# Folding the time-step stage of a state-space mixer into its stage of groups

## The chip, the cores and the metric

One core of a Trainium2 chip runs the whole program in one launch. The metric is the device time of that launch in microseconds, and lower is better.

## The reference, cut to what matters

Two decoder layers on 2 x 256 tokens of width 512, in float32. The change is in the second layer's mixer, which in the reference is this:

```python
H, P, N, G, K, I = 64, 64, 128, 8, 4, 4096          # B, L = 2, 256
proj = einsum('bld,pd->blp', hidden_states, in_proj_w)
gate, hbc, dt = proj[..., :I], proj[..., I:I + CONV_DIM], proj[..., -H:]
conv = conv_bias + sum over k < K of pad(hbc)[:, k:k + L, :] * conv_weight[:, k]
x, Bm, Cm = split(silu(conv))                        # heads x 64, groups x 128, groups x 128
dt_p = softplus(dt + dt_bias)
dA = exp(dt_p * -exp(A_log))
state = state * dA_t + (dt_p * x)_t (outer) B_t      # over time
y = state . C_t + x * D
y = rmsnorm_by_group(y) * norm_weight * silu(gate)
out = einsum('bli,di->bld', y, out_proj_w)
```

The recurrence is computed in closed form: the weight from time s to time t is exp(cum_t - cum_s), cum being the running sum of dt_p * A.

## The kernel before

The mixer runs in two stages, each a block of its own in which the five engines run their own streams, and a block starts when all engines have left the one ahead. The first, `mixer_steps`, splits the step weights on GpSimd, projects the steps on TensorE, takes softplus and the running sum, cuts the sum into three bf16 parts on VectorE, and sends these through DRAM to the rows `cum_rows` (the decay rows), from which a matmul can broadcast any head's row. While that goes on, TensorE projects the first three tiles of group 0 (READY = 3) into PSUM, and GpSimd splits weight tiles 6 to 8 into a high and a low part. The second stage, `mixer_groups`, goes through 8 groups: six tiles x, B and C are projected, ScalarE and VectorE apply the four taps of the convolution, the heads' decays are broadcast by TensorE and raised by ScalarE (`exps`), four gate tiles follow, and then the products, which are multiplied by the decays on VectorE. In group 0 the lists AFTER_FIRST and MIDWAY_FIRST say how many heads are broadcast behind, and in the middle of, each tile. The first broadcast waits for the decay rows. GpSimd works through the weight splits of the next group meanwhile.

Of the kernel before, what the change touches and what calls it, by code (L numbers as in the profile page):

```python
# [561 lines left out]
def layer0(nc, m, ps, tables, s):  # L562
    with ExitStack() as c:
# [77 lines left out]
        s.win_hi, s.wout_hi = at_end("mx_win_hi", [P, NT1, KD, P]), at_end("mx_wout_hi", [P, CT, D])  # L641
        lora(nc, m, ps, s)
# [106 lines left out]
def start_mixer_splits(pool, m, s):  # L749
    for j in range(EARLY):  # L750
        pool.wait_ge(s.ld_win[j], 16)
        split_tile(pool, m, s, 0, j)


def mixer_steps(nc, m, ps, s):

    H, W = H1, T
    with ExitStack() as c:
        sem = lambda n: c.enter_context(nc.semaphore(f"dt_{n}"))
        sb = lambda n, sh, dt=F32: c.enter_context(nc.sbuf_tensor(f"dt_{n}", sh, dt))  # L760
        raw, mag, e, ln, dt, dA, cum, r1, r2 = (sb(n, [H, W]) for n in ("raw", "mag", "e", "ln", "dt", "dA", "cum", "r1", "r2"))
        part, A, one = sb("part", [H, 3, W], BF16), sb("A", [H, 1]), sb("one", [H, S])
        projected, raw_ready, mag_ready, e_ready, ln_ready, dt_ready = (
            sem("projected"), sem("raw_ready"), sem("mag_ready"), sem("e_ready"), sem("ln_ready"), sem("dt_ready"))
        A_ready, nA_ready, dA_ready, cum_ready, parted, one_ready = (
            sem("A_ready"), sem("nA_ready"), sem("dA_ready"), sem("cum_ready"), sem("parted"), sem("one_ready"))
        turned, zeroed, stored = sem("turned"), sem("zeroed"), sem("stored")
        wdt_hi, wdt_cut, wdt_split = sb("wdt_hi", [P, KD, H1], F32R), sem("wdt_cut"), sem("wdt_split")
        block = c.enter_context(nc.Block())

        @block.tensor
        def _(pe):
            pe.wait_ge(m.ld_dt, 80)
            pe.wait_ge(wdt_split, 1)
            split_products(pe, ps[0:H, 4], [(wdt_hi[:, k], s.wdt_rest[:, k], m.xT_hi[:, k], m.xT_rest[:, k])
                                            for k in range(KD)]).then_inc(projected, 1)

            for j in range(READY):
                pe.wait_ge(s.win_split, j + 1)
                split_products(pe, ps[:, j], [(s.win_hi[:, j, k], s.win_rest[:, j, k], m.xT_hi[:, k], m.xT_rest[:, k])  # L780
                                              for k in range(KD)])
            pe.wait_ge(dt_ready, 1)
            for i in range(TT):
                last = pe.transpose(ps[:, 5, i * H:(i + 1) * H], dt[:, i * P:(i + 1) * P], m.ident[0:H, 0:H])
            last.then_inc(turned, 1)
            pe.wait_ge(cum_ready, B)
            for i in range(TT):
                last = pe.transpose(ps[:, 6, i * H:(i + 1) * H], cum[:, i * P:(i + 1) * P], m.ident[0:H, 0:H])
            last.then_inc(turned, 1)

        @block.scalar
        def _(act):
            act.wait_ge(m.ld_dt, 80)
            act.activation(A[:], s.alog[:], ACT.Exp).then_inc(A_ready, 1)

            act.wait_ge(raw_ready, 1)
            act.activation(mag[:], raw[:], ACT.Abs).then_inc(mag_ready, 1)
            act.wait_ge(mag_ready, 1)
            act.activation(e[:], mag[:], ACT.Exp, scale=-1.0).then_inc(e_ready, 1)
            act.wait_ge(e_ready, 1)  # L800
            act.activation(ln[:], e[:], ACT.Ln, bias=1.0).then_inc(ln_ready, 1)
            act.wait_ge(turned, 1)
            act.activation(s.dt_tok[:].rearrange("p i h -> p (i h)"), ps[:, 5, 0:TT * H], ACT.Copy)
            act.wait_ge(turned, 2)
            act.activation(s.ncum_tok[:].rearrange("p i h -> p (i h)"), ps[:, 6, 0:TT * H], ACT.Copy, scale=-1.0)

        @block.vector
        def _(dve):
            dve.wait_ge(m.ld_dt, 80)
            dve.memset(one[:], 1.0).then_inc(one_ready, 1)  # L810
            dve.wait_ge(A_ready, 1)
            dve.tensor_scalar(A[:], A[:], -1.0, None, ALU.mult).then_inc(nA_ready, 1)
            dve.wait_ge(projected, 1)
            dve.tensor_scalar(raw[:], ps[0:H, 4], s.dtb[:], None, ALU.add).then_inc(raw_ready, 1)
            dve.wait_ge(ln_ready, 1)
            dve.scalar_tensor_tensor(out=dt[:], in0=raw[:], scalar=0.0, in1=ln[:], op0=ALU.max, op1=ALU.add).then_inc(dt_ready, 1)
            dve.wait_ge(dt_ready, 1)
            dve.wait_ge(nA_ready, 1)

            dve.tensor_scalar(dA[:], dt[:], A[:], LEAST_LOG, ALU.mult, ALU.max).then_inc(dA_ready, 1)  # L820
            dve.wait_ge(dA_ready, 1)
            dve.wait_ge(one_ready, 1)
            for b in range(B):
                w = slice(b * S, (b + 1) * S)
                dve.tensor_tensor_scan(cum[:, w], one[:], dA[:, w], 0.0, ALU.mult, ALU.add).then_inc(cum_ready, 1)
            dve.wait_ge(cum_ready, B)

            dve.tensor_copy(part[:, 0], cum[:]).then_inc(parted, 1)
            dve.wait_ge(parted, 1)
            dve.tensor_tensor(r1[:], cum[:], part[:, 0], ALU.subtract).then_inc(parted, 1)  # L830
            dve.wait_ge(parted, 2)
            dve.tensor_copy(part[:, 1], r1[:]).then_inc(parted, 1)
            dve.wait_ge(parted, 3)
            dve.tensor_tensor(r2[:], r1[:], part[:, 1], ALU.subtract).then_inc(parted, 1)
            dve.wait_ge(parted, 4)
            dve.tensor_copy(part[:, 2], r2[:]).then_inc(parted, 1)
            dve.tensor_copy(s.sel[:], s.selrow[:])

            dve.tensor_copy(s.cum_rows[64:P].rearrange("p g b t -> p (g b) t"),
                            s.before[64:P].unsqueeze(1).to_broadcast([64, G1 * B, REACH]))  # L840

        @block.gpsimd
        def _(pool):
            pool.wait_ge(m.ld_dt, 80)
            split(pool, m, s.wdt[:].rearrange("p k n -> p (k n)"), wdt_hi[:].rearrange("p k n -> p (k n)"), s.wdt_rest[:].rearrange("p k n -> p (k n)"), wdt_cut, wdt_split, 0)
            pool.memset(s.cum_rows[0:64], 0.0).then_inc(zeroed, 1)

            for j in range(EARLY, EARLY + 3):
                pool.wait_ge(s.ld_win[j], 16)
                split_tile(pool, m, s, 0, j)  # L850

        @block.sync
        def _(sp):
            sp.wait_ge(zeroed, 1)
            sp.wait_ge(parted, 5)

            for q in range(3):
                sp.dma_start(s.parts_dram[q].rearrange("h g t -> g h t"), part[:, q]).then_inc(stored, 16)
            sp.wait_ge(stored, 48)
            parts = s.parts_dram.rearrange("q h g (b t) -> (q h) (g b) t", b=B)  # L860
            for w, at in ((slice(0, S), slice(0, S)), (slice(S, REACH), slice(P, S))):
                sp.dma_start(s.cum_rows[0:3 * HPG].rearrange("p g b t -> p (g b) t")[:, :, w], parts[:, :, at]).then_inc(s.spread, 16)


def mixer_groups(nc, m, ps, s, tables):
# [11 lines left out]
    AFTER_FIRST, MIDWAY_FIRST = [0, 1, 1, 2, 2, 2], [0, 0, 0, 1, 1, 1]  # L877
    with ExitStack() as c:
        sem = lambda n: c.enter_context(nc.semaphore(f"mx_{n}"))
        sb = lambda n, sh, dt=F32: c.enter_context(nc.sbuf_tensor(f"mx_{n}", sh, dt))  # L880
        xc = sb("xc", [P, NX, T])
        decay = sb("decay", [P, HPG, B, REACH])
        cb = sb("cb", [P, B, REACH])
# [23 lines left out]
        def _(sp):  # L907
            def turn(g, first):
                for j in range(NX):
                    sp.wait_ge(x_ready, g * NX + j + 1)  # L910
                    load_tile(sp, g + 1, j)
                for j in range(CT):
                    sp.wait_ge(gate_ready, g * CT + j + 1)
                    load_tile(sp, g + 1, NX + j)
                if not first:
                    sp.wait_ge(out_ready, g * TT)
                    load_wout(sp, g)
# [7 lines left out]
        def _(pe):  # L925
# [9 lines left out]
            def broadcast_cum(g, hh, first):  # L935

                if first and hh == 0:
                    pe.wait_ge(s.spread, 32)
                for b in range(B):
# [42 lines left out]
            def turn(g, first):  # L982
                after, mid = (AFTER_FIRST, MIDWAY_FIRST) if first else (AFTER, MIDWAY)
                hh = 0
                for j in range(NX):
# [6 lines left out]
                    if first and j < READY:  # L992
                        pe.sem_inc(x_ready, 1)
                    else:
# [48 lines left out]

            turn(0, True)
# [6 lines left out]
        def _(pool):  # L1051
# [16 lines left out]

            pool.wait_ge(s.ld_win[NT1 - 1], 16)
# [9 lines left out]
        def _(act):  # L1079
# [9 lines left out]

            def turn(g, first):  # L1090
                def tap0(j):
                    act.wait_ge(x_ready, g * NX + j + 1)
# [1050 lines left out]
```

## Time and profile before

| what | value |
|---|---|
| time, median of 3 runs | 1367.52 us (1365.23 to 1367.83) |
| the profiled execution's time; its span | 1364.88 us; 1363.1 us |
| TensorE busy | 1206.0 us, 88% of the span |
| VectorE busy | 855.4 us, 63% |
| GpSimd busy | 728.6 us, 53% |
| ScalarE busy | 681.8 us, 50% |
| stage of time steps in the span | from about 245.2 us |
| its two split instructions on GpSimd | 0.61 and 0.72 us, from 245.20 us |
| first instruction of the stage of groups | 269.16 us |
| last broadcast of a head's decay in group 0 | 286.65 us |
| products of group 0 begin, behind three gate tiles | 295.41 us |
| first broadcast of group 1 | 319.63 us |

The positions are in microseconds from the start of the span. Busy times are sums over the whole program. The mixer fills about the stretch from 245 to 730 us; the rest belongs to the other stages, which the change does not touch.

### The profile page before, as it was taken

To read this page: it belongs to the slowest core of one execution; us is meant where nothing else is said; L and a number is where in the kernel's file an instruction comes from. 1 tells how busy PE (TensorE), PEld (TensorE's weight loads), DVE (VectorE), ACT (ScalarE), POOL (GpSimd) and SP (SyncE) were. 2 spreads that over 40 slices of the span, in tenths; PEclk is the share of its full clock that TensorE was granted. 3 is DMA by queue.
4 is the path that set the end of the run, shared out by engine and by line. 5 is a ranking of instruction groups with operands and counts; after the bars stand their busy time and mean duration, and the time that the engine had idled before them with its cause. 6 is when DMAs were issued, how large, how long until landed. Compare 5 with 4: busy or idle time off the path is not lost. (4 is left out here: it accounts for less than half of the span.)

```text
span 1363.1 us, 20189 instructions
## 1 busy us (share of the span) xinstructions
PE 1206.0 (88%) x6044; PEld 890.2 (65%) x6044; DVE 855.4 (63%) x1532; ACT 681.8 (50%) x1451; POOL 728.6 (53%) x613
## 2 busy tenths in 40 slices
PE   7899867598999999999965999999999999999834
PEld 4455434366777777777753777777777777877624
DVE  2677363667668667777567656565655565655586
ACT  0555200156364373473612757575756666666523
POOL 0000004594696696876235857575757575756250
PEclk9899788799999999999976999999999999999957
DMA  9100000121221221121005102020102020200000
GB/s 356 48 0 0 0 1 0 31 62 47 70 69 65 74 69 62 54 85 54 0 31 202 46 8 70 8 69 8 69 8 69 8 69 8 69 0 31 0 35 31
DMA packets 29474, 67.72 MB, mean 50 GB/s; under 512 B 4800, under 2 KB 6528, under 8 KB 26880
## 3 DMA queue, kind: packets, MB, share of 16 engines
q1 hardware_dynamic: 27856, 64.51, 14.2%
q10 hardware_dynamic: 1584, 2.79, 0.6%
q8 instruction: 17, 0.28, 0.1%
q14 instruction: 17, 0.14, 0.0%
HBM read 66.04 MB, written 1.25 MB: 49 GB/s over the span
## 5 line engine op out<-in xcount | busy, mean ns | idle before, releaser
L76 PE MATMUL ps<-xT_hi,mx_win_hi 128*128 128x512 f32 x320 | 136.6, 427 | 0.0
L1175 DVE SCALAR_TENSOR_TENSOR mx_xc<-ps,mx_convw,mx_xc 128x510 f32<-128x510 f32 x144 | 107.2, 745 | 42.6 <-ACT mx_xc L1093 29.8
L77 PE MATMUL ps<-xT_rest,mx_win_hi 128*128 128x512 f32 x320 | 126.7, 396 | 0.0
L78 PE MATMUL ps<-xT_hi,mx_win_rest 128*128 128x512 f32 x320 | 126.6, 396 | 0.0
L1660 DVE CUSTOM_DVE_ANT_0 xa_neg<-ps,xa_nmask 128x512 f32<-128x512 f32 x128 | 88.2, 689 | 59.3 <-PE ps L78 56.9
L93 POOL TENSOR_TENSOR mx_win_rest<-mx_win,mx_win_hi 128x512 fp32r<-128x512 f32 x80 | 116.8, 1461 | 6.3
L1576 ACT ACTIVATE xa_prob<-xa_neg,xa_nmax 128x512 f32<-128x512 f32 x128 | 92.6, 723 | 52.7 <-DVE xa_nmax L1660 52.3
L91 POOL TENSOR_TENSOR mx_win_hi<-mx_win,zero 128x512 fp32r<-128x512 f32 x80 | 91.1, 1138 | 44.9 <-DMA mx_win<-in_win 24.8
L1643 DVE TENSOR_TENSOR xa_neg_rest<-xa_neg,xa_sq_hi 128x512 fp32r<-128x512 f32 x48 | 51.1, 1065 | 82.7 <-ACT xa_sq_hi L1561 82.7
L1673 DVE TENSOR_TENSOR xa_probT_rest<-ps,xa_probT_hi 128x512 fp32r<-128x512 f32 x128 | 87.5, 684 | 14.4 <-ACT xa_probT_hi L1586 13.9
L1100 ACT ACTIVATE mx_decay<-ps,mx_ncum_tok 128x256 f32<-128x256 f32 (+1 forms) x256 | 85.8, 428 | 3.5 <-PE ps L944 3.5
L91 POOL TENSOR_TENSOR mx_wout_hi<-mx_wout,zero 128x512 fp32r<-128x512 f32 x32 | 40.5, 1264 | 87.0 <-DMA mx_wout<-in_wout 87.0
L1389 POOL TENSOR_TENSOR xa_prob<-xa_prob,xa_rden 128x512 f32<-128x512 f32 x64 | 66.7, 1043 | 37.6 <-DVE xa_rden L1666 37.6
L67 PE MATMUL ps<-ident,xa_prob 128*128 128x128 f32 x512 | 78.4, 276 | 6.3 <-DVE xa_probT_rest L1673 5.5
L67 PEld LDWEIGHTS ps<-ident,xa_prob 128*128 128x128 f32 x512 | 58.5, 141 | 33.7 <-issue 26.7
L1133 ACT ACTIVATE mx_ysq<-mx_y 128x512 f32<-128x512 f32 x32 | 20.2, 632 | 116.9 <-DVE mx_y L1199 104.7
L1193 DVE TENSOR_TENSOR mx_decay<-mx_decay,mx_cb 128x768 f32<-128x768 f32 x64 | 77.7, 1258 | 0.0
L1586 ACT ACTIVATE xa_probT_hi<-ps 128x512 fp32r<-128x512 f32 x128 | 74.8, 584 | 4.2 <-PE ps L67 4.2
L91 POOL TENSOR_TENSOR xa_kT_hi<-xa_kT,zero 128x512 fp32r<-128x512 f32 x16 | 16.7, 1041 | 109.1 <-DVE xa_kT L1649 109.1
L76 PEld LDWEIGHTS ps<-xT_hi,mx_win_hi 128*128 128x128 f32 x320 | 60.6, 189 | 15.5 <-issue 1.4
L78 PEld LDWEIGHTS ps<-xT_hi,mx_win_rest 128*128 128x128 f32 x320 | 60.4, 189 | 14.6
L77 PEld LDWEIGHTS ps<-xT_rest,mx_win_hi 128*128 128x128 f32 x320 | 60.5, 189 | 11.1
(290 smaller groups left out, 3421.6 us busy)
## 6 DMA issues: line engine op xcount, KB each, us to landing
mx_win<-in_win SPq DMA_DIRECT2D x80, 256.0 KB, 2.6
xa_win<-in_xwin SPq DMA_DIRECT2D x48, 256.0 KB, 2.6
mx_wout<-in_wout SPq DMA_DIRECT2D x8, 1024.0 KB, 4.7
xa_wout<-in_xwout SPq DMA_DIRECT2D x8, 1024.0 KB, 4.8
ctx<-in_ctx SPq DMA_DIRECT2D x1, 2048.0 KB, 13.9
xa_ctxT<-in_ctxT SPq DMA_DIRECT2D x2, 1024.0 KB, 7.7
wqkv<-in_wqkv ACTq DMA_DIRECT2D x4, 384.0 KB, 7.3
xT<-in_xT SPq DMA_DIRECT2D x4, 256.0 KB, 7.4
```

The costliest lines, as they stand in the source:

```text
L67: last = pe.transpose(psum_bank[:, k * P:(k + 1) * P], src[:, k * P:(k + 1) * P], ident)
L76: pe.matmul(out, a_hi, b_hi, start=start and n == 0, stop=False)
L77: pe.matmul(out, a_hi, b_lo, start=False, stop=False)
L78: last = pe.matmul(out, a_lo, b_hi, start=False, stop=stop and n == len(terms) - 1)
L91: pool.tensor_tensor(hi, x, m.zero[:].to_broadcast([P, x.shape[-1]]), ALU.add).then_inc(cut, 1)
L93: pool.tensor_tensor(rest, x, hi.bitcast(F32), ALU.subtract).then_inc(done, 1)
L1100: last = act.activation(decay[:, hh, b, w], ps[:, (3, 6)[b], w], ACT.Exp, bias=s.ncum_tok[:, 2 * b + half, bass.ds(g * HPG + hh, 1)])
L1175: dve.scalar_tensor_tensor(out=acc[:, :, n:], in0=src[:, :, 0:S - n], scalar=s.convw[:, bass.ds(g, 1), j, KC - 1 - n], in1=acc[:, :, n:], ...
L1193: dve.tensor_tensor(decay[:, hh], decay[:, hh], cb[:], ALU.mult).then_inc(m_done, 1)
L1576: act.activation(prob[:, sl], neg[:, u % 2], ACT.Exp, scale=-1.0, bias=nmax[:, sl:sl + 1], accum_out=den[:, sl:sl + 1]).then_inc(exped, 1)
L1660: dve.tensor_tensor_reduce(neg[:, u % 2], ps[:, u % 2], s.nmask[:, qb], 1.0, 3.0e38, ALU.add, ALU.min, nmax[:, sl:sl + 1]).then_inc(masked, 1)
L1673: dve.tensor_tensor(probT_rest[:, w % 2, :, t0:t0 + P], ps[:, 2 + u % 2].rearrange("p (k t) -> p k t", k=NB), probT_hi[:, w % 2, :, t0:t0 ...
```

## The change

The step weights are split in the norm ahead of the mixer. The stage of time steps is no stage any more: each engine's part of it becomes a function that this engine calls at the head of its stream in the stage of groups. ScalarE takes the first tap of the three ready tiles ahead of the copies of the step tables. VectorE fills the constant half of `cum_rows`, and the selector, ahead of and within the chain of the steps, where it did this behind it. GpSimd goes from the memset and the splits of tiles 6 to 8 straight on to tile 9, the output weights and the next group. The tensors of the steps lie in the memory of `decay`. The heads of group 0 are all broadcast behind tile 4: three behind it, one in the middle of tile 5 and four behind that.

The diff, with the body of the removed function left out:

```diff
@@ -639,6 +639,7 @@
 
         at_end = lambda n, sh: s.until_mixer_ends.enter_context(nc.sbuf_tensor(n, sh, F32R, side="right"))
         s.win_hi, s.wout_hi = at_end("mx_win_hi", [P, NT1, KD, P]), at_end("mx_wout_hi", [P, CT, D])
+        s.wdt_hi = at_end("mx_wdt_hi", [P, KD, H1])
         lora(nc, m, ps, s)
 
 
@@ -747,119 +748,121 @@
 
 
 def start_mixer_splits(pool, m, s):
+    pool.wait_ge(m.ld_dt, 80)
+    split(pool, m, s.wdt[:].rearrange("p k n -> p (k n)"), s.wdt_hi[:].rearrange("p k n -> p (k n)"),
+          s.wdt_rest[:].rearrange("p k n -> p (k n)"), s.wdt_cut, s.wdt_split, 0)
     for j in range(EARLY):
         pool.wait_ge(s.ld_win[j], 16)
         split_tile(pool, m, s, 0, j)
 
 
-def mixer_steps(nc, m, ps, s):
...
+class Steps:
+    def __init__(self, nc, c, at):
+        H, W = H1, T
+        self.sem = sem = lambda n: c.enter_context(nc.semaphore(f"dt_{n}"))
+
+        def sb(n, sh, dt=F32):
+            nonlocal at
+            t = nc.alloc_sbuf_tensor_at(f"dt_{n}", sh, dt, offset=at)
+            at += -(-int(np.prod(sh[1:])) * (2 if dt == BF16 else 4) // 32) * 32
+            return t
+        self.raw, self.mag, self.e, self.ln, self.dt, self.dA, self.cum, self.r1, self.r2 = (
+            sb(n, [H, W]) for n in ("raw", "mag", "e", "ln", "dt", "dA", "cum", "r1", "r2"))
+        self.part, self.A, self.one = sb("part", [H, 3, W], BF16), sb("A", [H, 1]), sb("one", [H, S])
+        self.projected, self.raw_ready, self.mag_ready, self.e_ready, self.ln_ready, self.dt_ready = (
+            sem("projected"), sem("raw_ready"), sem("mag_ready"), sem("e_ready"), sem("ln_ready"), sem("dt_ready"))
+        self.A_ready, self.nA_ready, self.dA_ready, self.cum_ready, self.parted, self.one_ready = (
+            sem("A_ready"), sem("nA_ready"), sem("dA_ready"), sem("cum_ready"), sem("parted"), sem("one_ready"))
+        self.turned, self.zeroed, self.stored, self.placed = sem("turned"), sem("zeroed"), sem("stored"), sem("placed")
+        self.tok_done = sem("tok_done")
+
+
+def steps_tensor(pe, m, ps, s, d, x_ready):
+    H = H1
+    pe.wait_ge(m.ld_dt, 80)
+    pe.wait_ge(s.wdt_split, 1)
+    split_products(pe, ps[0:H, 4], [(s.wdt_hi[:, k], s.wdt_rest[:, k], m.xT_hi[:, k], m.xT_rest[:, k])
+                                    for k in range(KD)]).then_inc(d.projected, 1)
+    for j in range(READY):
+        pe.wait_ge(s.win_split, j + 1)
+        split_products(pe, ps[:, j], [(s.win_hi[:, j, k], s.win_rest[:, j, k], m.xT_hi[:, k], m.xT_rest[:, k])
+                                      for k in range(KD)]).then_inc(x_ready, 1)
+    pe.wait_ge(d.dt_ready, 1)
+    for i in range(TT):
+        last = pe.transpose(ps[:, 5, i * H:(i + 1) * H], d.dt[:, i * P:(i + 1) * P], m.ident[0:H, 0:H])
+    last.then_inc(d.turned, 1)
+    pe.wait_ge(d.cum_ready, B)
+    for i in range(TT):
+        last = pe.transpose(ps[:, 6, i * H:(i + 1) * H], d.cum[:, i * P:(i + 1) * P], m.ident[0:H, 0:H])
+    last.then_inc(d.turned, 1)
+
+
+def steps_scalar(act, m, s, d):
+    act.wait_ge(m.ld_dt, 80)
+    act.activation(d.A[:], s.alog[:], ACT.Exp).then_inc(d.A_ready, 1)
+    act.wait_ge(d.raw_ready, 1)
+    act.activation(d.mag[:], d.raw[:], ACT.Abs).then_inc(d.mag_ready, 1)
+    act.wait_ge(d.mag_ready, 1)
+    act.activation(d.e[:], d.mag[:], ACT.Exp, scale=-1.0).then_inc(d.e_ready, 1)
+    act.wait_ge(d.e_ready, 1)
+    act.activation(d.ln[:], d.e[:], ACT.Ln, bias=1.0).then_inc(d.ln_ready, 1)
+
+
+def steps_scalar_tokens(act, ps, s, d):
+    act.wait_ge(d.turned, 1)
+    act.activation(s.dt_tok[:].rearrange("p i h -> p (i h)"), ps[:, 5, 0:TT * H1], ACT.Copy).then_inc(d.tok_done, 1)
+    act.wait_ge(d.turned, 2)
+    act.activation(s.ncum_tok[:].rearrange("p i h -> p (i h)"), ps[:, 6, 0:TT * H1], ACT.Copy, scale=-1.0).then_inc(d.tok_done, 1)
+
+
+def steps_vector(dve, m, ps, s, d):
+    dve.wait_ge(m.ld_dt, 80)
+    dve.memset(d.one[:], 1.0).then_inc(d.one_ready, 1)
+    dve.wait_ge(d.A_ready, 1)
+    dve.tensor_scalar(d.A[:], d.A[:], -1.0, None, ALU.mult).then_inc(d.nA_ready, 1)
+    dve.tensor_copy(s.cum_rows[64:P].rearrange("p g b t -> p (g b) t"),
+                    s.before[64:P].unsqueeze(1).to_broadcast([64, G1 * B, REACH])).then_inc(d.placed, 1)
+    dve.wait_ge(d.projected, 1)
+    dve.tensor_scalar(d.raw[:], ps[0:H1, 4], s.dtb[:], None, ALU.add).then_inc(d.raw_ready, 1)
+    dve.tensor_copy(s.sel[:], s.selrow[:]).then_inc(d.placed, 1)
+    dve.wait_ge(d.ln_ready, 1)
+    dve.scalar_tensor_tensor(out=d.dt[:], in0=d.raw[:], scalar=0.0, in1=d.ln[:], op0=ALU.max, op1=ALU.add).then_inc(d.dt_ready, 1)
+    dve.wait_ge(d.dt_ready, 1)
+    dve.wait_ge(d.nA_ready, 1)
+    dve.tensor_scalar(d.dA[:], d.dt[:], d.A[:], LEAST_LOG, ALU.mult, ALU.max).then_inc(d.dA_ready, 1)
+    dve.wait_ge(d.dA_ready, 1)
+    dve.wait_ge(d.one_ready, 1)
+    for b in range(B):
+        w = slice(b * S, (b + 1) * S)
+        dve.tensor_tensor_scan(d.cum[:, w], d.one[:], d.dA[:, w], 0.0, ALU.mult, ALU.add).then_inc(d.cum_ready, 1)
+    dve.wait_ge(d.cum_ready, B)
+    dve.tensor_copy(d.part[:, 0], d.cum[:]).then_inc(d.parted, 1)
+    dve.wait_ge(d.parted, 1)
+    dve.tensor_tensor(d.r1[:], d.cum[:], d.part[:, 0], ALU.subtract).then_inc(d.parted, 1)
+    dve.wait_ge(d.parted, 2)
+    dve.tensor_copy(d.part[:, 1], d.r1[:]).then_inc(d.parted, 1)
+    dve.wait_ge(d.parted, 3)
+    dve.tensor_tensor(d.r2[:], d.r1[:], d.part[:, 1], ALU.subtract).then_inc(d.parted, 1)
+    dve.wait_ge(d.parted, 4)
+    dve.tensor_copy(d.part[:, 2], d.r2[:]).then_inc(d.parted, 1)
+
+
+def steps_gpsimd(pool, m, s, d):
+    pool.memset(s.cum_rows[0:64], 0.0).then_inc(d.zeroed, 1)
+    for j in range(EARLY, EARLY + 3):
+        pool.wait_ge(s.ld_win[j], 16)
+        split_tile(pool, m, s, 0, j)
+
+
+def steps_sync(sp, s, d):
+    sp.wait_ge(d.zeroed, 1)
+    sp.wait_ge(d.parted, 5)
+    for q in range(3):
+        sp.dma_start(s.parts_dram[q].rearrange("h g t -> g h t"), d.part[:, q]).then_inc(d.stored, 16)
+    sp.wait_ge(d.stored, 48)
+    parts = s.parts_dram.rearrange("q h g (b t) -> (q h) (g b) t", b=B)
+    for w, at in ((slice(0, S), slice(0, S)), (slice(S, REACH), slice(P, S))):
+        sp.dma_start(s.cum_rows[0:3 * HPG].rearrange("p g b t -> p (g b) t")[:, :, w], parts[:, :, at]).then_inc(s.spread, 16)
 
 
 def mixer_groups(nc, m, ps, s, tables):
@@ -874,12 +877,14 @@
     AFTER = [1, 1, 1, 2, 1, 2]
     MIDWAY = [0, 0, 0, 1, 0, 1]
 
-    AFTER_FIRST, MIDWAY_FIRST = [0, 1, 1, 2, 2, 2], [0, 0, 0, 1, 1, 1]
+    AFTER_FIRST, MIDWAY_FIRST = [0, 0, 0, 0, 3, 5], [0, 0, 0, 0, 0, 1]
     with ExitStack() as c:
         sem = lambda n: c.enter_context(nc.semaphore(f"mx_{n}"))
         sb = lambda n, sh, dt=F32: c.enter_context(nc.sbuf_tensor(f"mx_{n}", sh, dt))
         xc = sb("xc", [P, NX, T])
+        steps_at = -(-nc.sbuf_base // 32) * 32
         decay = sb("decay", [P, HPG, B, REACH])
+        d = Steps(nc, c, steps_at)
         cb = sb("cb", [P, B, REACH])
         dtx = sb("dtx", [P, TT, D])
         y, y_rest = tensor_and_rest(nc, c, "mx_y", [P, CT, T])
@@ -909,6 +914,8 @@
                 for j in range(NX):
                     sp.wait_ge(x_ready, g * NX + j + 1)
                     load_tile(sp, g + 1, j)
+                    if first and j == READY - 1:
+                        steps_sync(sp, s, d)
                 for j in range(CT):
                     sp.wait_ge(gate_ready, g * CT + j + 1)
                     load_tile(sp, g + 1, NX + j)
@@ -936,6 +943,8 @@
 
                 if first and hh == 0:
                     pe.wait_ge(s.spread, 32)
+                    pe.wait_ge(d.placed, 2)
+                    pe.wait_ge(d.tok_done, 2)
                 for b in range(B):
                     if not (first and hh == 0):
                         pe.wait_ge(exp_done, (g * HPG + hh - 1) * B + b + 1)
@@ -989,9 +998,7 @@
                     if j >= 3:
                         pe.wait_ge(tapped, 3 * (g * NX + j - 2))
                     midway = (lambda h=hh: broadcast_cum(g, h, first)) if mid[j] else None
-                    if first and j < READY:
-                        pe.sem_inc(x_ready, 1)
-                    else:
+                    if not (first and j < READY):
                         project_in(g, j, XB[j], midway).then_inc(x_ready, 1)
                     if j == 0 and not first:
                         sum_squares(g - 1)
@@ -1041,6 +1048,7 @@
                                                  start=(half == 0), stop=(half == 1), skip_group_check=True)
                     last.then_inc(y_ready, 1)
 
+            steps_tensor(pe, m, ps, s, d, x_ready)
             turn(0, True)
             with pe.Fori(1, G1) as g:
                 turn(g, False)
@@ -1066,6 +1074,7 @@
                     pool.wait_ge(s.ld_wout, 16 * (g + 1))
                     split_wout(pool, m, s, g)
 
+            steps_gpsimd(pool, m, s, d)
             pool.wait_ge(s.ld_win[NT1 - 1], 16)
             split_tile(pool, m, s, 0, NT1 - 1)
             pool.wait_ge(s.ld_wout, 16)
@@ -1087,11 +1096,12 @@
                 act.wait_ge(gated, g * CT + k + 1)
                 act.activation(y_hi[:, k], y[:, k], ACT.Copy).then_inc(y_cut, 1)
 
+            def tap0(g, j):
+                act.wait_ge(x_ready, g * NX + j + 1)
+                act.activation(xc[:, j], ps[:, XB[j]], ACT.Identity,
+                               bias=s.convb[:, bass.ds(g, 1), j], scale=s.convw[:, bass.ds(g, 1), j, KC - 1]).then_inc(tap0_done, 1)
+
             def turn(g, first):
-                def tap0(j):
-                    act.wait_ge(x_ready, g * NX + j + 1)
-                    act.activation(xc[:, j], ps[:, XB[j]], ACT.Identity,
-                                   bias=s.convb[:, bass.ds(g, 1), j], scale=s.convw[:, bass.ds(g, 1), j, KC - 1]).then_inc(tap0_done, 1)
 
                 def exps(hh):
                     for b in range(B):
@@ -1108,7 +1118,8 @@
                 for j in range(NX):
                     for h in range(hh, hh + mid[j]):
                         exps(h)
-                    tap0(j)
+                    if not (first and j < READY):
+                        tap0(g, j)
                     if j == 0 and not first:
                         rsqrt(g - 1)
                     for h in range(hh + mid[j], hh + after[j]):
@@ -1133,6 +1144,12 @@
                     act.activation(ysq[:, k % 2], y[:, k], ACT.Square).then_inc(sq_done, 1)
                 act.preload_act_table_set(EXP_LN)
 
+            steps_scalar(act, m, s, d)
+            act.wait_ge(s.ld_tab, 80)
+            for j in range(READY):
+                tap0(0, j)
+            steps_scalar_tokens(act, ps, s, d)
+            act.wait_ge(d.tok_done, 2)
             turn(0, True)
             with act.Fori(1, G1) as g:
                 turn(g, False)
@@ -1203,6 +1220,9 @@
                 add_squares(g, CT - 1)
 
             dve.sem_inc(s.x_summed, TT)
+            steps_vector(dve, m, ps, s, d)
+            dve.wait_ge(s.ld_tab, 80)
+            dve.wait_ge(d.tok_done, 1)
             turn(0, True)
             with dve.Fori(1, G1) as g:
                 turn(g, False)
@@ -1218,7 +1238,6 @@
 
 
 def mixer(nc, m, ps, tables, s):
-    mixer_steps(nc, m, ps, s)
     mixer_groups(nc, m, ps, s, tables)
 
 
@@ -1242,6 +1261,7 @@
     s.ld_win, s.ld_wout = [sem(f"ld_win{j}") for j in range(NT1)], sem("ld_wout")
     s.ld_tab, s.x_summed, s.spread = sem("ld_mx_tab"), sem("x_summed"), sem("spread")
     s.win_cut, s.win_split, s.wout_cut, s.wout_split = sem("win_cut"), sem("win_split"), sem("wout_cut"), sem("wout_split")
+    s.wdt_cut, s.wdt_split = sem("wdt_cut"), sem("wdt_split")
     return s
```

## Rows read from the trace of the kernel before

**Rows 1.** Timeline of all engines from 245 to 273 us.

```profile
263.06 2.01 SPq L858 DMA_DIRECT2D cum_parts<-dt_part  x3
...
272.14 0.82 PE L944 MATMUL ps<-mx_cum_rows,mx_sel 128*128 128x384 bf16 x2 [11.45 <-DMA mx_cum_rows<-cum_parts]
```

**Rows 2.** The same timeline: GpSimd and VectorE in the stage of steps.

```profile
246.55 5.21 POOL L846 MEMSET mx_cum_rows<- 64x6144 bf16 x1
...
255.20 1.62 POOL L93 TENSOR_TENSOR mx_win_rest<-mx_win,mx_win_hi 128x512 fp32r<-128x512 f32 x1
...
255.70 1.40 DVE L820 TENSOR_SCALAR dt_dA<-dt_dt,dt_A 64x512 f32<-64x512 f32 x1
...
263.59 3.36 DVE L839 CAST mx_cum_rows<-mx_before 64x6144 bf16<-64x6144 f32 x1
```

**Rows 3.** Line 1193 (decay products): durations min/median/max, then group 0 on the timeline.

```profile
L1193 DVE TENSOR_TENSOR mx_decay<-mx_decay,mx_cb x64: 939/949/2049, 300.0 to 687.0; 128x768 f32<-128x768 f32 x64
...
300.03 10.75 DVE L1193 TENSOR_TENSOR mx_decay<-mx_decay,mx_cb 128x768 f32<-128x768 f32 x8
```

More of the change, by code:

```diff
@@ L752, in start_mixer_splits @@
         split_tile(pool, m, s, 0, j)
-def mixer_steps(nc, m, ps, s):
[L757 to L763, printed above, removed]
+class Steps:
[11 more added lines that the diff above has]
+        self.projected, self.raw_ready, self.mag_ready, self.e_ready, self.ln_ready, self.dt_ready = (
@@ L764, in mixer_steps @@
             sem("projected"), sem("raw_ready"), sem("mag_ready"), sem("e_ready"), sem("ln_ready"), sem("dt_ready"))
-        A_ready, nA_ready, dA_ready, cum_ready, parted, one_ready = (
+        self.A_ready, self.nA_ready, self.dA_ready, self.cum_ready, self.parted, self.one_ready = (
             sem("A_ready"), sem("nA_ready"), sem("dA_ready"), sem("cum_ready"), sem("parted"), sem("one_ready"))
-        turned, zeroed, stored = sem("turned"), sem("zeroed"), sem("stored")
-        wdt_hi, wdt_cut, wdt_split = sb("wdt_hi", [P, KD, H1], F32R), sem("wdt_cut"), sem("wdt_split")
@@ L769, in mixer_steps @@
[L769 to L862, printed above, removed]
+        self.turned, self.zeroed, self.stored, self.placed = sem("turned"), sem("zeroed"), sem("stored"), sem("placed")
```

## The prediction

> The stretch from the step weights to group 0's products is bound by a chain: steps on VectorE, rows through DRAM, then ScalarE's decays. The stores start at 263.06 us and the first broadcast follows at 272.14 us, 9.1 us later; TensorE idles for 11.45 us ahead of it [rows 1].
>
> The change takes the weight split, about 1.3 us, off the head of this chain. The taps of three tiles and two projections move into the idle time, but the 9.1 us through DRAM stay on the path, and behind them eight heads on ScalarE and one tile remain. Without new waits I estimate that the broadcast starts 1.5 us earlier and group 0's products about 4 us earlier.
>
> What is added is contention of VectorE with GpSimd. The step product took 1.40 us and ended at 257.10 us, just behind a GpSimd subtraction that ended at 256.82 us [rows 2]. The 3.36 us fill of the decay rows ran with GpSimd idle; now it meets the memset of 5.21 us, and if it waits for that, the steps start some 4 us late [rows 2]. The cuts into parts, so far undisturbed, now meet splits as well. I expect about 3 us of loss on average. In return GpSimd finishes the next group's splits sooner: the eight decay products of group 0 took 10.75 us, where the fastest 0.939 us each would make 7.5 us, and I expect 2 us of this back [rows 3]. The sum is 4 - 3 + 2 = 3 us less, 1367.5 - 3 = 1364.5 us.
>
> The strongest way to the other side: the fill waits out the memset and each cut waits for a split, the rows arrive 6 us later than before, and the time is 1371 us.
>
> I predict 1364.5 us, between 1360 and 1370 us 8 times in 10; faster by over 0.2% 0.47, within 0.2% 0.31, slower 0.22.

## The result and the profile after

The changed kernel is slower.

| | median | range | ratio to the kernel before |
|---|---|---|---|
| before | 1366.84 us | 1363.12 to 1367.91 | |
| changed | 1371.72 us | 1368.08 to 1375.62 | 1.0045, 95% interval 1.0035 to 1.0055 |

Each median is of 12 runs. The ratio stands for 6.1 us of 1366.84 us (4.8 to 7.5 us); the medians themselves lie 4.9 us apart. The profiled execution of the changed kernel is the slowest of its twelve (1375.62 us, span 1373.4 us), so positions are compared from a mark that all runs have: the start of VectorE's memset of ones in the steps (`dt_one`, at 245.29 us before and at 246.11 us after).

| us from that memset | before | changed |
|---|---|---|
| steps start (`dt_raw`) | 6.03 | 8.60 |
| stores of the parts start | 17.77 | 24.04 |
| first broadcast of group 0 | 26.85 | 34.49 |
| products of group 0 begin | 50.12 | 56.25 |
| first broadcast of group 1 | 74.34 | 80.12 |

At the end of group 0 (the first broadcast of group 1) the changed kernel is 5.8 us late, which lies within the interval of the measured difference. The spans of the two profiled executions differ by 10.3 us; 0.8 us of that lie ahead of the mark and 3.7 us behind group 0, where the work is the same.

The timeline of all engines after the change, which answers to [rows 1] and [rows 2] (columns: start, duration, engine, line, operation, names, shapes):

```profile
246.25 5.21 POOL L851 MEMSET mx_cum_rows<- 64x6144 bf16 x1 [13.94 <-POOLq L2013]
...
246.44 8.23 DVE L823 CAST mx_cum_rows<-mx_before 64x6144 bf16<-64x6144 f32 x1
251.43 4.14 POOL L91 TENSOR_TENSOR mx_win_hi<-mx_win,zero 128x512 fp32r<-128x512 f32 x1
...
254.71 0.74 DVE L826 TENSOR_SCALAR dt_raw<-ps,mx_dtb 64x512 f32<-64x512 f32 x1
...
257.47 1.33 DVE L829 SCALAR_TENSOR_TENSOR dt_dt<-dt_raw,dt_ln 64x512 f32<-64x512 f32 x1 [1.36 <-ACT dt_ln L808]
...
258.84 1.38 DVE L832 TENSOR_SCALAR dt_dA<-dt_dt,dt_A 64x512 f32<-64x512 f32 x1
...
260.25 3.01 DVE L837 TENSOR_TENSOR_SCAN dt_cum<-dt_one,dt_dA 64x256 f32<-64x256 f32 x2
...
263.30 1.08 DVE L839 CAST dt_part<-dt_cum 64x512 bf16<-64x512 f32 x1
...
264.41 1.63 DVE L841 TENSOR_TENSOR dt_r<-dt_cum,dt_part 64x512 f32<-64x512 f32 x1
...
268.92 1.15 DVE L847 CAST dt_part<-dt_r 64x512 bf16<-64x512 f32 x1
...
270.15 2.00 SPq L861 DMA_DIRECT2D cum_parts<-dt_part  x3
...
272.34 0.79 PE L76 MATMUL ps<-xT_hi,mx_win_hi 128*128 128x512 f32 x1 [8.57 <-DVE mx_xc L1192]
...
280.60 0.50 PE L953 MATMUL ps<-mx_cum_rows,mx_sel 128*128 128x384 bf16 x2
```

The fill of the constant half of the decay rows (VectorE's cast of 64x6144) took 3.36 us before and takes 8.23 us here. It starts 0.19 us behind GpSimd's memset and ends 3.21 us behind that memset's end (251.46 us), which is about its own length alone. GpSimd's next split, usually 1.04 us long, then shows 4.14 us and ends 0.90 us behind the fill. The five cuts of the running sum into bf16 parts, which before took 0.42 us (casts) and 0.68 us (subtractions), take 1.08 to 1.15 and 1.63 us, now that GpSimd works beside them. The stores start at 270.15 us.

The waits from 244 to 330 us (line waiting, what it waited for: total, times, longest):

```profile
ACT dt_mag L804 <- DVE dt_raw L826: 9.4, 1, 9.4
...
PE ps L76 <- DVE mx_xc L1192: 8.6, 1, 8.6
```

TensorE's 11.45 us of idling ahead of the first broadcast have become 8.6 us ahead of tile 3, whose bank waits for the taps of the first ready tile, and the taps wait on VectorE behind the late cuts. In the new order the first broadcast, at 280.60 us, comes behind tiles 3 and 4. It shows no wait for the rows, so VectorE's late chain reaches group 0 here through the taps. ScalarE waits 9.4 us for the first step, which the fill holds up.

The decay products of the 64 heads, which answer to [rows 3], durations first and then group 0:

```profile
L1210 DVE TENSOR_TENSOR mx_decay<-mx_decay,mx_cb x64: 940/949/2048, 307.0 to 695.8; 128x768 f32<-128x768 f32 x64
...
306.98 9.59 DVE L1210 TENSOR_TENSOR mx_decay<-mx_decay,mx_cb 128x768 f32<-128x768 f32 x8
```

The products took 10.75 - 9.59 = 1.16 us less here. GpSimd's splits of group 1's first tiles did not end sooner, though. GpSimd before, then after:

```profile
306.37 1.85 POOL L93 TENSOR_TENSOR mx_win_rest<-mx_win,mx_win_hi 128x512 fp32r<-128x512 f32 x1
```

```profile
311.79 1.16 POOL L91 TENSOR_TENSOR mx_win_hi<-mx_win,zero 128x512 fp32r<-128x512 f32 x1 [4.03 <-DMA mx_win<-in_win]
313.03 1.86 POOL L93 TENSOR_TENSOR mx_win_rest<-mx_win,mx_win_hi 128x512 fp32r<-128x512 f32 x1
```

These splits pause for 14.5 us (before) and 13.6 us (after) behind the last line shown. That line ends 62.9 us behind the mark before and 68.8 us after. In the changed kernel GpSimd waits 4.03 us for a weight load in the middle of the decay products, and so works beside fewer of them.

### The profile page after: what moved, and what is told of

Same layout as the page of the kernel before. It is cut to its first block and busy times, and to the rows that moved or that the text cites. A ratio compares the mean times of both kernels' runs of the same rounds, so it can differ in the third digit from the quotient of the medians.

```text
span 1373.4 us, 20179 instructions
## 1 busy us (share of the span) xinstructions
PE 1214.3 (88%) x6044; PEld 897.0 (65%) x6044; DVE 864.1 (63%) x1532; ACT 681.7 (50%) x1451; POOL 731.3 (53%) x613
```

## The experiments

Two theories stood after the traces. The first: VectorE waits for GpSimd in the fill and in the steps, so the decay rows come late and set the end of group 0. Its rival: the new order of the heads, all behind tile 4, leaves TensorE and ScalarE waiting for each other, and the late rows are not what counts. The first four kernels ran together on one chip, where the kernel before took 1364.64 us; the fifth ran later beside a kernel before of 1365.36 us. Ratios are to the kernel before of the same call.

### Memset moved to the norm ahead

```diff
 def start_mixer_splits(pool, m, s):
+    pool.memset(s.cum_rows[0:64], 0.0).then_inc(s.zeroed, 1)
     pool.wait_ge(m.ld_dt, 80)
...
 def steps_gpsimd(pool, m, s, d):
-    pool.memset(s.cum_rows[0:64], 0.0).then_inc(d.zeroed, 1)
```

> The changed kernel with the memset of the lower half of the decay rows moved into the norm ahead of the mixer, where GpSimd is idle. Theory (VectorE waits for GpSimd, and late decay rows set the end of group 0): in the changed kernel the fill took 8.23 us, alone 3.36 us; it should now take about 4 us, the steps should start at about 250.8 instead of 254.71 us, the stores about 4 us earlier than 270.15 us, and the time should fall by about 4 us from the changed kernel's 1371.7 us. The cuts into parts stay at about 6.8 us together. Rival (the order of the heads, all behind tile 4, costs the time, and the rows are not what is waited for): the stores come earlier, the products of group 0 do not, and the time stays within 1 us.

Measured: 1367.15 us, ratio 1.0015 (0.9994 to 1.0037), against 1.0045 of the changed kernel. Its timeline on VectorE:

```profile
247.32 3.75 DVE L824 CAST mx_cum_rows<-mx_before 64x6144 bf16<-64x6144 f32 x1
251.53 0.74 DVE L827 TENSOR_SCALAR dt_raw<-ps,mx_dtb 64x512 f32<-64x512 f32 x1 [0.46 <-PE ps L78]
...
259.97 1.31 DVE L840 CAST dt_part<-dt_cum 64x512 bf16<-64x512 f32 x1
```

The fill takes 3.75 us, and the first step now waits for TensorE's projection. The steps start 4.54 us behind the mark instead of 8.60, the stores 20.07 instead of 24.04 us. The cuts stay slow. The ratio falls by 0.30%, about 4 us, as the first theory named; the interval of this run is 3 us wide to either side. In the profiled execution less of it arrives: the products of group 0 begin 1.7 us earlier and the first broadcast of group 1 comes 2.8 us earlier. The three gate tiles ahead of the products took 10.62 us at a mean granted clock of 0.78, against 8.50 us at 1.00 in the changed kernel.

### Splits held until the parts are cut

```diff
 def steps_gpsimd(pool, m, s, d):
     pool.memset(s.cum_rows[0:64], 0.0).then_inc(d.zeroed, 1)
+    pool.wait_ge(d.parted, 5)
     for j in range(EARLY, EARLY + 3):
```

> The changed kernel with GpSimd waiting, ahead of the split of tile 6, until VectorE has cut the sum into its parts; the memset stays where it is. Theory (contention): the fill still takes about 8.2 us, the five instructions of the cut take 2.6 us instead of 6.6 us and the two step products about 1.1 instead of 2.7 us, so the stores start 4 to 6 us earlier than 270.15 us and the time falls by 4 to 6 us. GpSimd's later work may give back 1 us, as the decay products of group 0 meet its splits again. Rival (order of the heads): the time stays within 1 us.

Measured: 1364.67 us, ratio 1.0001 (0.9987 to 1.0015). Its timeline on VectorE:

```profile
244.49 8.23 DVE L823 CAST mx_cum_rows<-mx_before 64x6144 bf16<-64x6144 f32 x1
...
255.53 0.68 DVE L829 SCALAR_TENSOR_TENSOR dt_dt<-dt_raw,dt_ln 64x512 f32<-64x512 f32 x1 [1.43 <-ACT dt_ln L808]
256.25 0.48 DVE L832 TENSOR_SCALAR dt_dA<-dt_dt,dt_A 64x512 f32<-64x512 f32 x1
256.76 1.26 DVE L837 TENSOR_TENSOR_SCAN dt_cum<-dt_one,dt_dA 64x256 f32<-64x256 f32 x2
258.06 0.42 DVE L839 CAST dt_part<-dt_cum 64x512 bf16<-64x512 f32 x1
258.51 0.68 DVE L841 TENSOR_TENSOR dt_r<-dt_cum,dt_part 64x512 f32<-64x512 f32 x1
```

The fill is as slow as before the edit, and all that follows is fast: the two products 1.16 instead of 2.71 us, the cuts 2.62 instead of 6.64 us, and the two scans, of which nothing had been expected, 1.26 instead of 3.01 us. The stores start 16.74 us behind the mark, 7.3 us earlier, where 4 to 6 had been expected; the ratio falls by 0.44%, 6.0 us. The decay products of group 0 rose to 11.62 us, as GpSimd's splits now run beside them.

### Both edits

> The changed kernel with both edits: memset in the norm ahead, and splits held until the parts are cut. Theory (contention): the fill takes about 3.4 us, the steps start at about 250 us, the stores at about 260.5 us, the first broadcast at about 270 us, and the time falls by 8 to 10 us from the changed kernel's, to about 1362.5 us, below the 1366.8 us of the kernel before. Rival (order of the heads): the time stays above that of the kernel before.

Measured: 1360.92 us, ratio 0.9967 (0.9949 to 0.9986), below the kernel before. Its timeline:

```profile
245.48 3.36 DVE L824 CAST mx_cum_rows<-mx_before 64x6144 bf16<-64x6144 f32 x1
...
249.70 0.74 DVE L827 TENSOR_SCALAR dt_raw<-ps,mx_dtb 64x512 f32<-64x512 f32 x1 [0.86 <-PE ps L78]
...
252.50 5.95 SPq L905 DMA_DIRECT2D mx_win<-in_win  x3
...
257.34 0.42 DVE L848 CAST dt_part<-dt_r 64x512 bf16<-64x512 f32 x1
...
258.56 2.00 SPq L862 DMA_DIRECT2D cum_parts<-dt_part  x3
...
268.90 0.50 PE L954 MATMUL ps<-mx_cum_rows,mx_sel 128*128 128x384 bf16 x2
```

The stores start 13.41 us behind the mark, 10.6 us earlier than in the changed kernel, and the time falls by 0.78% of it, some 10.6 us, where 8 to 10 had been expected. For the stores the two edits nearly add up: 4.0 and 7.3 us singly. The stores start 0.80 us behind the last cut, against 0.08 us in the changed kernel: on SyncE three weight loads stand ahead of them, and the last is issued until 258.45 us. The decay products took 9.22 us. GpSimd waited 4.60 us for a weight load among them, so holding the splits did not slow them here as it did alone. The heads are still all behind tile 4, so the rival's prediction fails.

### The old order of the heads

```diff
-    AFTER_FIRST, MIDWAY_FIRST = [0, 0, 0, 0, 3, 5], [0, 0, 0, 0, 0, 1]
+    AFTER_FIRST, MIDWAY_FIRST = [0, 1, 1, 2, 2, 2], [0, 0, 0, 1, 1, 1]
```

> The changed kernel with the old lists of heads (0, 1, 1, 2, 2, 2 behind the tiles, one in the middle of tiles 3, 4 and 5). Rival (order of the heads): the time falls by 4 to 5 us, to that of the kernel before. Theory (contention): the rows still arrive at about 279 us; from there the old order needs the 15 us that the kernel before needed from its first broadcast to its last, so the last broadcast is at about 294 us as in the changed kernel (293.76 us), and the time stays within 1.5 us of it.

Measured: 1369.23 us, ratio 1.0038 (1.0019 to 1.0057), an interval that holds the changed kernel's 1.0045. Its timeline on TensorE:

```profile
278.76 0.82 PE L953 MATMUL ps<-mx_cum_rows,mx_sel 128*128 128x384 bf16 x2 [14.41 <-DMA mx_cum_rows<-cum_parts]
...
293.87 0.50 PE L953 MATMUL ps<-mx_cum_rows,mx_sel 128*128 128x384 bf16 x2
```

With tile 3 put behind the first heads again, TensorE waits 14.41 us for the rows. The products begin 55.94 us behind the mark, against 56.25 us. The order of the heads is not the cause.

### The kernel before with held splits

```diff
         def _(pool):                                   # in mixer_steps of the kernel before
...
+            pool.wait_ge(parted, 5)
             for j in range(EARLY, EARLY + 3):
```

> The kernel before, with one edit: GpSimd's splits of tiles 6 to 8 wait in the stage of steps until the parts are cut. The question is how much of the 0.33% by which the changed kernel with both edits beats the kernel before comes from contention that the kernel before had too. Theory (contention alone): the two step products and the two scans take about 2.4 us instead of 6.0 us, as in the changed kernel with held splits, so the stores start 3.5 us earlier and the time falls by 3 to 3.5 us, to a ratio of about 0.9975; of the 0.33% the restructuring itself then holds only about 1 us. Rival (the restructuring is worth 4 us by itself): the kernel before gains less than 1 us from held splits, since the start of the stage of groups, not the rows, then holds up the first broadcast.

Measured: 1366.76 us, ratio 1.0011 (1.0002 to 1.0021): nothing gained. Its timelines, first all engines, then TensorE:

```profile
258.90 2.01 SPq L859 DMA_DIRECT2D cum_parts<-dt_part  x3
...
268.06 1.26 POOL L93 TENSOR_TENSOR mx_win_rest<-mx_win,mx_win_hi 128x512 fp32r<-128x512 f32 x1
```

```profile
269.97 0.80 PE L945 MATMUL ps<-mx_cum_rows,mx_sel 128*128 128x384 bf16 x2 [10.20 <-PEq L758]
```

The stores start 14.07 us behind the mark instead of 17.77, as the first theory had it. But the next stage cannot start before GpSimd has left this one at 269.3 us, so the first broadcast is released by the boundary and no longer by the rows, and the decay products of group 0 take 11.95 us. So the kernel before cannot gain the 0.33% by holding its splits inside this stage, as the rival had it. It does not show that the restructuring is worth 4 us by itself, since the edit also puts GpSimd's work in front of the boundary. The splits moved behind the boundary, into the next stage, were not tried.

## Why the prediction was wrong

**The main cause.** VectorE's chain from the steps to the stores of the decay rows got slower because GpSimd now works beside all of it. Two edits to the changed kernel show it: GpSimd's memset of the decay rows moved to the norm ahead, and GpSimd's weight splits held until the chain was done. With both it took 1360.92 us, 0.33% below the kernel before; without them it is 0.45% above. The stores start 24.04 us behind a common mark (VectorE's memset of ones at the head of the steps) in the changed kernel, 13.41 us with both edits, and 17.77 us in the kernel before.

**What the prediction said.** It put the gain of the restructuring at 4 us, the loss to contention of VectorE with GpSimd at 3 us on average and the return on the decay products at 2 us, forecast 1364.5 us against a measured 1371.72 us, and named a way to 1371 us. There, the fill (VectorE's cast of the constant half of the decay rows) waits out the memset, and each cut of the running sum into parts waits for a split.

**The step that failed: contention taken at 3 us.** The new waits cost 8.1 us. The 3 us were an average over cases, where the trace of before already showed what one such meeting costs. There the second step product, a 64x512 operation, took 1.40 us and ended 0.28 us behind a GpSimd subtraction. In the changed kernel every operation of the chain that reads two SBUF operands, or copies or scales within SBUF, meets GpSimd:

| operation on VectorE | changed | with GpSimd held off | loss |
|---|---|---|---|
| fill of the constant rows, 64x6144 | 8.23 us | 3.36 us | 4.87 us |
| two step products | 2.71 us | 1.16 us | 1.55 us |
| two scans | 3.01 us | 1.26 us | 1.75 us |
| five cuts into parts | 6.64 us | 2.62 us | 4.02 us |

These add to 12.2 us, and 10.6 us of it reach the stores. With GpSimd held off, the first step waits 0.86 us for its projection, and the stores start 0.80 us behind the last cut (0.08 us in the changed kernel), behind weight loads on SyncE. The products and scans were just as slow before the change (2.98 and 3.04 us). The fill and the cuts ran undisturbed there, so only their waits are new: 4.05 us of the fill, as far as it delays the steps, and 4.02 us of the cuts, 8.1 us together. Against the kernel before, the fill starts the steps 2.6 us later (8.60 instead of 6.03 us behind the mark, though the weight split of 1.3 us is gone), the cuts add 4.0 us, and products and scans are 0.3 us shorter: the stores start 6.3 us later. The way that was given as the strongest to the other side is what happened.

**How the wait goes.** The fill began 0.19 us behind GpSimd's memset and ended 3.21 us behind the memset's end, about its own length of 3.36 us: by these ends it did not run slowly, it waited. GpSimd's next split then took 4.14 instead of 1.04 us and ended 0.90 us behind the fill. So memset, fill and split took turns by whole instructions. The Trainium skill, page "SBUF — State Buffer", section "Who interferes with whom", says that the two engines share one pair of ports. By the same section of the Trainium skill, a VectorE instruction in a two-port mode contends with GpSimd, and whoever issues first has the pair for the whole instruction; a VectorE instruction with two SBUF inputs contends with a GpSimd instruction that reads SBUF. The trace agrees, in the fill behind the memset (8.23 against 3.36 us) and in the subtractions beside the splits (1.63 against 0.68 us).

**How the late chain reaches group 0.** The prediction had the way of the rows through DRAM, 9.1 us from the stores to the first broadcast, on the path. In the changed kernel it is 10.45 us, and the rows are not what is waited for. With the old order of the heads put back, the first broadcast waited for the rows and came 8.03 us behind the start of the stores; by this distance, an estimate, they are there 2.4 us ahead of the first broadcast of the changed kernel. That one waits its turn on TensorE behind tiles 3 and 4, and tile 3 waits 8.57 us for the taps, which VectorE takes up behind the cuts. The edits moved stores and taps together.

**The gain of 4 us came out at about half.** The forecast was that without new waits group 0's products begin 4 us earlier. An estimate from the trace: the new waits are 8.1 us and the products begin 6.1 us later than before (56.25 against 50.12 us behind the mark), which leaves 2 us of gain. With both edits the first broadcast of group 1 comes 4.0 us earlier than before (70.37 against 74.34 us), and the time is 0.33% lower, 4.5 us. But these edits also take away the waits in products and scans that the kernel before had, 3.6 us, so it is luck that this number meets the forecast 4 us. Holding the splits in the kernel before brought nothing (ratio 1.0011), though its stores started 3.7 us earlier: its next stage could not start before GpSimd had finished the held splits, so the first broadcast came only 1.7 us earlier, and the decay products then took 11.95 instead of 10.75 us. What holding the splits gains in the changed kernel, the boundary took back there; splits moved behind the boundary in the kernel before were not tried.

**The return of 2 us was 1.16 us, and came in another way.** The eight decay products of group 0 took 9.59 instead of 10.75 us. The prediction gave as the reason that GpSimd finishes the next group's splits sooner. It did not: the last of them ahead of a long pause ended 68.8 us behind the mark instead of 62.9 us. GpSimd waited 4.03 us for a weight load while the products ran, and so worked beside fewer of them; the right sign is luck. With these sizes the sum is 2 - 8.1 + 1.2, about 5 us of loss, near the 5.8 us by which group 1 starts late.

**What did not matter.** With the old order of the heads put back in the changed kernel, the ratio was 1.0038 instead of 1.0045, and group 0's products began 0.3 us earlier. The two tiles projected ahead of the heads save about as much as the heads lose that no tile covers any more: the first broadcast came 2.4 us later in the changed kernel than with the old order, and the products still began at nearly the same place.

## What to carry to other kernels

When work is moved into the shadow of a wait, list what the other engine of the pair VectorE and GpSimd will be doing at that time: here a 3.36 us fill put beside a 5.21 us memset took 4.9 us longer, and 4.05 us of that reached the critical chain. Where the trace of before shows one instruction that waited for the other engine's instruction, charge every instruction of the moved chain a wait of that kind (0.9 us for the step product there, 0.7 to 0.95 us for each cut here), and do not average it with the case of no wait. A stage boundary that looks idle can shield a chain: in the kernel before GpSimd's last split of the stage ended at 259.64 us and the cuts began at 260.21 us. Taking the boundary away let GpSimd run on into the five cuts, and one wait that held it back turned 0.45% of loss into no measurable change.

## What the runs showed of the hardware

- The scan over 256 elements took 0.63 us with GpSimd idle and 1.5 us beside it (two of them 1.26 against 3.01 us). Before the change they were just as slow (3.04 us), and the wait showed there as duration, not as idle time.
- A GpSimd memset, which reads nothing, held up a VectorE cast that began 0.19 us behind it: the cast took 8.23 instead of 3.36 us and ended 3.21 us behind the memset.
- With both edits TensorE's three gate tiles of group 0 took 10.64 us at a mean granted clock of 0.78, where the kernel before and the changed kernel took 8.56 and 8.50 us at 1.00. Their matmuls took 0.63 us each up to 286.7 us, which is the 1.2 GHz level (granted clock 0.50), and 0.39 us behind that. With one edit alone it was much the same: 10.62 us at 0.78 with the memset moved, 10.02 us at 0.83 with the splits held. In the stretch ahead of the gate tiles TensorE had been busy for 3.23 of 5.40 us with both edits, at a mean granted clock of 0.77, and for 2.52 of 5.10 us in the changed kernel, at 1.00, so that stretch alone does not explain it; what lowered the clock was not tried. About 2 us more may lie there.
